# Forty products of ones ahead of the first chunk, its low products by halves, and two A products a step later

## What was changed

Three edits, all in TensorE's own order:

1. `keep_busy(40)` in place of `keep_busy(30)`.
2. In `first_tiles(0)` alone, the two low products x_lo w_hi of W's first half go ahead of the high ones of its second half. For k from 1 to 7 the order stays.
3. In units 4 and 5, `rank_a(u + 2)` stands behind chunk 2 of the first tile in place of behind chunk 1. `turn_at(u + 2)` stays behind chunk 4.

```diff
                     for t in range(UT):
                         pe.matmul(main(t, half), x_hi[:, 0, k, x[t]], w_hi[:, k, o[half]], start=(k == 0), stop=False)
-                pe.wait_ge(x_lo_done, low_pieces(0, h))
-                for t in range(UT):
-                    for half in range(HALVES):
-                        pe.matmul(main(t, half), x_lo[:, 0, k, x[t]], w_hi[:, k, o[half]], start=False, stop=False)
+                    if k == 0:
+
+                        pe.wait_ge(x_lo_done, low_pieces(0, h))
+                        for t in range(UT):
+                            pe.matmul(main(t, half), x_lo[:, 0, k, x[t]], w_hi[:, k, o[half]], start=False, stop=False)
+                if k:
+                    pe.wait_ge(x_lo_done, low_pieces(0, h))
+                    for t in range(UT):
+                        for half in range(HALVES):
+                            pe.matmul(main(t, half), x_lo[:, 0, k, x[t]], w_hi[:, k, o[half]], start=False, stop=False)
                 pe.wait_ge(w_lo_done, k + 1)
...
             pe.wait_ge(bf_ones_made, 1)
-            keep_busy(30)
+            keep_busy(40)
...
                 elif u in (4, 5):
-                    base(t0, range(1, 2))
+                    base(t0, range(1, 3))
                     rank_a(u + 2)
-                    base(t0, range(2, 5))
+                    base(t0, range(3, 5))
                     turn_at(u + 2)
                     base(t0, range(5, KC)).then_inc(tile_done, 1)
```

## What the kernel has to compute

```python
base = x @ W_base.T + b_base          # x: 2048 x 1024, W_base: 1024 x 1024, float32
a = x @ A.T                           # A: 16 x 1024
Bu = B_user[user_indices]             # 2048 x 1024 x 16, gathered from 1250 entries
Bi = B_item[item_indices]
user_part = jnp.einsum('bor,br->bo', Bu, a)
item_part = jnp.einsum('bor,br->bo', Bi, a)
common_part = a @ W_common.T
return base + 2.0 * (user_part + item_part + common_part)
```

## The kernel as it stood

| | us |
|---|---|
| median of 3 runs (232.67 to 233.12) | 232.75 |
| the profiled execution | 232.4 |
| its span, first to last instruction | 230.8 |
| TensorE busy | 223.8 |
| VectorE busy | 173.2 |
| ScalarE busy | 55.5 |
| GpSimd busy | 72.5 |

### Profiler output for the unedited kernel

The page is one execution under the profiler, slowest core; times in us unless marked ns, Lnnn a source line. Parts: engine busy times, 40 slices in busy tenths (PEclk is TensorE's granted clock), DMA queues, the critical chain, the costliest instruction groups (busy, mean ns, idle before and its releaser), DMA issues.

```text
span 230.8 us, 2934 instructions
## 1 busy us (share of the span) xinstructions
PE 223.8 (97%) x1103; PEld 179.6 (78%) x1103; DVE 173.2 (75%) x224; ACT 55.5 (24%) x82; POOL 72.5 (31%) x76
## 2 busy tenths in 40 slices
PE   6999999999999999999999999989999999999994
PEld 6788777887778788788886778767887888878883
DVE  1779986399999599998765869999999997870000
ACT  3687515441020330102103211210202100130021
POOL 5000450045234143445542123553435545100000
PEclk9999999999999999999999999999999999999999
DMA  6999999687769774798999779864564686840031
GB/s 209 387 408 358 246 327 376 173 263 246 303 208 292 288 280 173 247 310 301 248 361 329 309 299 317 320 244 179 196 237 185 223 209 186 258 145 3 3 122 59
DMA packets 14671, 56.70 MB, mean 246 GB/s; under 512 B 4068, under 2 KB 4452, under 8 KB 10668
## 3 DMA queue, kind: packets, MB, share of 16 engines
q0 software_dynamic: 7488, 34.78, 44.4%
q1 hardware_dynamic: 6880, 21.20, 25.7%
q10 hardware_dynamic: 288, 0.52, 0.6%
HBM read 63.67 MB, written 10.49 MB: 321 GB/s over the span
## 4 chain that ended last, share of the span: by engine, by line
PE 69%; DMA 14%; DVE 12%; issue 2%; ACT 1%; POOL 0%; POOLq 0%; DVEq 0%
PE main_ps L937 16%; PE main_ps L938 15%; PE main_ps L939 15%; DMA rows<-table,fetch 10%; DVE acc_lo_raw L657 8%; PE main_ps L967 3%; PE main_ps L971 3%; DMA out<-out_sb 3%; PE main_ps L975 3%; PE ps_a L891 3%; PE main_ps L995 2%; PE ps_a L892 2%; DVE x_lo L571 2%; DMA w_lo_raw<-w_t 2%; PE ps_b L908 2%
## 5 line engine op out<-in xcount | busy, mean ns | idle before, releaser
L657 DVE SCALAR_TENSOR_TENSOR acc_lo_raw<-rows,a_entry,acc_lo_raw 128x1024 f32<-128x1024 f32 x75 | 96.2, 1283 | 9.7 <-DMA rows<-table,fetch 7.8
L362 POOL DMA_INDIRECT rows<-table,fetch x48 | 62.5, 1301 | 117.2 <-DVE acc_lo_raw L657 82.7
L937 PE MATMUL main_ps<-w_hi,x_hi 128*128 128x512 f32 x224 | 89.1, 398 | 0.0
L939 PE MATMUL main_ps<-w_hi,x_lo 128*128 128x512 f32 x224 | 87.4, 390 | 0.0
L938 PE MATMUL main_ps<-w_lo,x_hi 128*128 128x512 f32 x224 | 87.3, 390 | 0.0
L939 PEld LDWEIGHTS main_ps<-w_hi,x_lo 128*128 128x128 f32 x224 | 42.1, 188 | 9.1
L937 PEld LDWEIGHTS main_ps<-w_hi,x_hi 128*128 128x128 f32 x224 | 42.1, 188 | 8.4
L938 PEld LDWEIGHTS main_ps<-w_lo,x_hi 128*128 128x128 f32 x224 | 42.1, 188 | 8.1
L464 ACT ACTIVATE out_sb<-main_ps 128x1024 f32<-128x1024 f32 x15 | 15.3, 1025 | 60.2 <-PE main_ps L1007 35.8
L571 DVE TENSOR_TENSOR x_lo<-x_lo_raw,x_hi 128x1024 fp32r<-128x1024 f32 (+2 forms) x19 | 19.7, 1052 | 3.9 <-ACT x_hi L426 3.6
L426 ACT ACTIVATE x_hi<-x_lo_raw 128x1024 fp32r<-128x1024 f32 (+2 forms) x18 | 16.7, 945 | 23.6 <-DMA x_lo_raw<-x_t 23.6
(11 more groups left out here) (99 smaller groups left out, 143.4 us busy)
## 6 DMA issues: line engine op xcount, KB each, us to landing
out<-out_sb SPq DMA_DIRECT2D x15, 512.0 KB, 6.5
x_lo_raw<-x_t SPq DMA_DIRECT2D x14, 512.0 KB, 8.6
w_lo_raw<-w_t SPq DMA_DIRECT2D x7, 512.0 KB, 7.9
x_lo_raw<-x_t SPq DMA_DIRECT2D x3, 256.0 KB, 6.2
rows<-table,fetch POOLq DMA_INDIRECT x48, 7.9
w_lo_raw<-w_t ACTq DMA_DIRECT2D x2, 256.0 KB, 4.0
out<-out_sb SPq DMA_DIRECT2D x2, 256.0 KB, 2.4
out_sb<-table SPq DMA_DIRECT2D x6, 64.0 KB, 12.2
```

The lines of the kernel that those rows point to most:

```text
L362: pool.indirect_dma_start(out=rows[:, n % SLOTS, :], out_offset=None, in_=table_chunks, in_offset=bass.IndirectOffsetOnAxis(ap=fetch[:, s, ...
L657: return dve.scalar_tensor_tensor(to, rows_r, a_r, to, ALU.mult, ALU.add)
L937: pe.matmul(to, x_hi[:, u % RING, k, x], w_hi[:, k, o], start=start, stop=False)
L939: return pe.matmul(to, x_lo[:, u % RING, k, x], w_hi[:, k, o], start=False, stop=stop)
```

## A guess before measuring

TensorE was taken to bound the kernel, busy 223.8 of 230.8 us, so only its idle or slow time could be won. 1.50 + 1.36 = 2.86 us off 232.75 gave 229.9 us, range 229.3 to 231.6.

## Timing with the edit

The kernel now needs 1.1% less time.

| | before | after |
|---|---|---|
| median, us | 232.92 (4 runs, 232.67 to 233.12) | 230.24 (4 runs, 229.68 to 230.59) |
| ratio | | 0.9886, 95% interval 0.9848 to 0.9924 |
| profiled execution, us | 232.4 | 229.68 |
| span, us | 230.8 | 228.1 |
| TensorE busy, us | 223.8 | 223.0 |

The forecast was 229.9 us. The kernel is faster by 1.1%, clear of the 0.2%. Repeated as e5 it gave 230.01 against 231.89, ratio 0.9933 (0.9894 to 0.9973): faster again, but by 1.6 us (0.6 to 2.5 by the interval), and so by less than the 2.86 of the forecast. In the tables of the experiments medians, ranges and ratios leave out executions in which the core was disturbed; a ratio there is not the quotient of the two medians shown, and differs from it by up to 0.3%.

A forecast was written before the change was run, and what follows sets the result against it.

The forecast's parts named there:

- The sum: Whole kernel: 1.50 us from the start plus 1.36 from the moved rank_a, 2.86 us off; chance 0.55.
- D: TensorE's lead when chunk 1 starts: 1.50 us, or about 0.15 if the clock level rises no earlier.
- part 3: rank_a(6) and rank_a(7) one step later: six products, 1.36 us, cover their waits for x_lo; gain 1.36 us.
- E: How much earlier the x_lo inputs of rank_a(6) and rank_a(7) come than in the kernel before.
- Part 1: Before the first real product: ten more ones fill TensorE's gap, overrun 0 to 0.27 us, may bring its upper clock level forward.
- Part 2: Chunk 0's reorder: worth 0.10 of the 1.50 us at the upper clock level, 0.1 to 0.2 at the lower.
- D reaches the rest: After the start: VectorE moves with TensorE, so the lead of 1.50 us was let pass whole to later work.
- 1.36 + E: Gain when the wait at rank_a(7) fixes it; 1.36 us is the floor unless inputs come later than before.
- E = D: x_lo inputs come earlier by TensorE's whole lead: no wait at rank_a(6), 0.29 us left at rank_a(7).
- Rival 1: Chunk 0: the clock level rises no earlier, D is 0.15, gain 1.51 us, time 231.2; chance 0.20.
- Rival 2: rank_a(7): D doesn't reach unit 7's x_lo, DMA being the limit; gain 1.36 us, time 231.4; chance 0.12.
- Rivals 3 and 4: Unit 6's load lands late: 3, nothing measurable, 232.4 to 232.9, chance 0.07; 4, behind gathers, 232.1 or 234.3, chance 0.06.

The follow-up runs named there:

- e5: The whole change again, timed against the kernel before: 230.01 us against 231.89, ratio 0.9933.
- e9: The change with thirty ones in place of forty, reorder and moved rank_a kept: 231.12 us, ratio 0.9968 to the kernel before.
- e2: Kernel before with only the two rank_a moved one step later, thirty ones, old order: 229.98 us, ratio 0.9908.
- e11: The change with thirty ones and both rank_a two steps later than before: 230.60 us, ratio 0.9946 to the kernel before.
- e1: Kernel before with only forty ones, old order of chunk 0 and old places of rank_a: 231.52 us, ratio 0.9961.
- e3: Kernel before with only the new order of chunk 0, thirty ones: 232.44 us, ratio 1.0011.
- e4: The change without its reorder of chunk 0 (forty ones and moved rank_a): 230.21 us, ratio 0.9903 to the kernel before.
- e10: The change with no ones at all: 231.46 us, ratio 0.9980 to the kernel before.
- e8: The change with 24 ones that begin only when GpSimd's constants are made: 230.64 us, ratio 0.9978 to the kernel before.
- e6: The change with both rank_a one further step later, behind chunk 3, forty ones: 229.42 us, ratio 0.9916 to the kernel before.
- e12: The change with rank_a(7) alone one further step later, forty ones: 229.58 us, ratio 0.9892 to the kernel before.

## Review

### Why the prediction was right

**The sum.** 2.86 us forecast, 2.72 measured in the profiles; D 1.50 against 1.25, of which 0.17 is w_lo's later arrival in that execution. The rest is that the four products behind w_lo took 1.04 us (7.75 to 8.79) in place of 0.91, less the 0.05 by which they followed it more closely than assumed. The end lies where the formula of part 3 puts it with the measured E, 1.36 + 1.32 = 2.68. One more size was off, and hidden by this: a wait's idle time is counted from the modelled end of the product before, 0.39 us after its start, while the next could start after 0.23. The two waits, 0.98 and 0.67, so cost 1.14 and 0.83, and the 0.50 of the profile after is 0.66 (153.55 - 152.66 - 0.23). With both gone the most to be had was D + 1.97, not D + 1.65; in e5, where rank_a(7) didn't wait, the span is 3.5 us shorter than before, with D = 1.32, which is 0.2 more than even this gives.

**Luck.** That the forecast time was met so closely is in part luck. D was read from a profile with a late rise, and the runs of before on which the forecast stands lie between 232.67 and 233.12, while the 73 later ones counted in the tables reach from 230.4 to 234.1. Against those the change won 1.6 us in e5, and the 2.86 of the forecast lies outside the interval.

**Part 1, the ones.** That they fill the gap and overrun it by next to nothing: right, 5.54 against inputs ready at 5.40. That the level rises before the real work is far on: right in each of the six profiles with forty. Wrong was what the trace before was taken for: "the rise stays at 9.0" as a property of the kernel. With thirty ones it came early in two profiles of five (8.43 and 8.63 for chunk 1), with the stop in place. The slow products of 512 columns numbered eight in the kernel before, eleven in e9 and none in e2 and e11. The rule that I weighed, the Trainium skill's (TensorE: Matmul & The Clock Gate, Part 1) that the number of slow products differs from run to run, describes these rows. On one chip the runs of before spread from 230.4 to 233.8 us, those of the change from 229.0 to 230.8. That this is the clock alone isn't shown: e1, with forty ones and the old places of rank_a, spread from 230.5 to 233.4, and the gathered rows of part 3 land at differing times too. I had used the 0.45 us between three runs of before as a sign of a small spread; the later runs show that these were too few. The ones' worth in the median is therefore a share of D, not the 1.5 of one profile against another: 0.9 to 1.1 us in e1, and 0.8 (by the ratios) to 1.1 between e5 and e9, which ran on different chips.

**Part 2, the order.** Worth 0.10 to 0.2 in the prediction; not to be told in e3 or between e4 and e5. Not contradicted, not shown. In the profile of e3 chunk 1 starts 0.09 us earlier than before.

**D reaches the rest.** Right in this execution: 1.32 at the start of the sums and 1.32 at x_lo(7,1). In others the second differs; see part 3.

**Part 3.** The mechanism is right in place and size: no wait shown at rank_a(6) in ten of the eleven profiles of kernels with at least one step (0.34 in e10), and 1.36 + E in the profile after. What was taken too firmly is E = D. Both, and the span, are against the kernel before; in e5, where rank_a(7) didn't wait, the last column is no limit:

| profile | D | E | wait at rank_a(7) | span shorter by | 1.36 + E |
|---|---|---|---|---|---|
| after | 1.25 | 1.32 | 0.50 | 2.7 | 2.68 |
| e2 | 1.41 | 0.79 | 1.15 | 2.2 | 2.15 |
| e4 | 1.27 | 1.00 | 0.70 | 2.4 | 2.36 |
| e8 | 1.42 | 0.60 | 1.33 | 2.0 | 1.96 |
| e9 | -0.62 | -0.57 | 0.34 | 0.8 | 0.79 |
| e5 | 1.32 | 2.27 | none | 3.5 | 3.63 |

In all five profiles with one step in which rank_a(7) waited the formula holds within 0.1 us, with thirty ones as with forty. E lies from 0.8 us under D to nearly 1.0 over it in these rows (1.1 under it in e11). The timelines of VectorE show where it is made. These are its last waits ahead of x_lo(7,1), in the kernel before, after, in e2 and in e5:

```profile
134.35 2.60 DVE L657 SCALAR_TENSOR_TENSOR acc_lo_raw<-rows,a_entry,acc_lo_raw 128x1024 f32<-128x1024 f32 x2 [1.60 <-DMA rows<-table,fetch]
133.02 2.61 DVE L657 SCALAR_TENSOR_TENSOR acc_lo_raw<-rows,a_entry,acc_lo_raw 128x1024 f32<-128x1024 f32 x2 [1.62 <-DMA rows<-table,fetch]
133.54 2.61 DVE L657 SCALAR_TENSOR_TENSOR acc_lo_raw<-rows,a_entry,acc_lo_raw 128x1024 f32<-128x1024 f32 x2 [1.28 <-DMA rows<-table,fetch]
132.07 2.61 DVE L657 SCALAR_TENSOR_TENSOR acc_lo_raw<-rows,a_entry,acc_lo_raw 128x1024 f32<-128x1024 f32 x2 [1.22 <-DMA rows<-table,fetch]
```

From there to x_lo(7,1) VectorE takes 19.24 to 19.26 us in each of the fourteen profiles. So E is by how much earlier these gathered rows were there, and it follows TensorE's lead only as far as they do. Most of it stands already at the wait for rows that ended at 117.08 in the kernel before: 115.54 after, 115.92 in e2, 114.68 in e5. What makes the gathers land at differing times was not tested.

**The rivals.** Rival 1 (no earlier rise) didn't come true with forty ones; it describes executions with thirty. Rival 2 (the wait at rank_a(7) fixes the gain) is true in mechanism, the gain stands at 1.36 + E, but E followed, with 1.32 in the profile after. Rivals 3 and 4, a late load of unit 6, were in none of the profiles with forty ones and a moved rank_a: no wait shows at rank_a(6) there. In e4 its x_lo was ready at 126.37 and it began at 126.42, so the margin can be nothing. They weren't provoked by an experiment.

### What to carry to other kernels

A stop ahead of the first real work may cost more than its own length: in some executions the products behind it ran at the lower level of TensorE's clock for up to 4.7 us. Filling it up to the moment at which the inputs come is worth a try; judge it by many runs or several profiles, since one profile shows one draw, of the kernel before as well. A step moved behind one more piece of the same work cost nothing here and covers a wait of the length of that piece. What is won beyond that is fixed by the input that is late, so follow that back to its own last wait: here it was gathered rows, not TensorE. Then look at who is late next, which was VectorE's info, two steps on.

### What the runs showed of the hardware

- The level of TensorE's clock rose, after the same thirty ones and a stop of 0.66 to 1.08 us, before the first real product (e2, e11) or only 3.7 to 4.7 us behind it (before, e3, e9). After forty ones it rose during the last ones or the first real pairs. The clock figure of the windows shows 1.00 in all of them over the first 20 us; only the spacing of the starts, 0.43 against 0.23 us for 512 columns, tells it.
- The 24 late ones of e8 were enough for an early rise in its profile, though they started 1.7 us later than the forty.
- The kernel before, the same program on one chip, took from 230.4 to 233.8 us in 26 executions. The kernels with forty ones and both rank_a moved stayed between 228.9 and 230.8 in 39, on more than one chip (after, e4, e5, e6, e12).
- The rows for which VectorE waits last ahead of x_lo(7,1) were there at 132.07 to 134.92 us in the fourteen profiles, and 1.5 us apart in two profiles (e2, e5) whose chunk 1 began within 0.1 us of each other.
